# A mixture of experts on one core: second product turned, gathers six ahead, twelve experts' weights on chip

**Profiler page.** The page is one execution under the profiler, slowest core; times in us unless marked ns, Lnnn a source line. Parts: engine busy times, 40 slices in busy tenths (PEclk is TensorE's granted clock), DMA queues, the critical chain, the costliest instruction groups (busy, mean ns, idle before and its releaser), DMA issues. The chain is left out here.

```text
span 3093.1 us, 48694 instructions
## 1 busy us (share of the span) xinstructions
PE 2575.0 (83%) x14092; PEld 1769.3 (57%) x14092; DVE 1700.5 (55%) x2283; ACT 1120.5 (36%) x1306; POOL 1155.8 (37%) x899
## 2 busy tenths in 40 slices
PE   3099995889989988999971699969893699999978
PEld 1099994464655546465540699956551366566546
DVE  5822224757677676757678322238447544444457
ACT  1022223746656574755740122213341212222212
POOL 2034443657556665755640244410112112212100
PEclk8599997999999999999985799979896567667679
DMA  5167763000000000000012377740110000000001
GB/s 180 56 202 247 246 211 112 1 7 0 7 7 0 7 0 7 0 7 6 1 42 91 115 248 247 246 119 1 52 58 17 21 21 14 14 20 14 14 18 48
DMA packets 92282, 210.65 MB, mean 68 GB/s; under 512 B 9536, under 2 KB 55072, under 8 KB 79520
## 3 DMA queue, kind: packets, MB, share of 16 engines
q1 hardware_dynamic: 73760, 184.48, 16.8%
q0 software_dynamic: 18432, 25.18, 4.1%
HBM read 171.88 MB, written 41.94 MB: 69 GB/s over the span
## 5 line engine op out<-in xcount | busy, mean ns | idle before, releaser
L906 POOL TENSOR_TENSOR attn_total<-attn_total,attn_pr 128x1024 f32<-128x1024 f32 x128 | 317.3, 2479 | 29.4 <-ACT attn_pr L936 12.7
L931 ACT ACTIVATE attn_pr<-attn_pS 128x1024 f32<-128x1024 f32 x256 | 248.4, 1020 | 137.5 <-PE attn_pS L1003 137.4
L1013 PE MATMUL attn_pO<-attn_pr,attn_va 128*64 128x512 f32 x1024 | 258.2, 624 | 41.9 <-DVE attn_qk L831 40.7
L836 DVE RECIPROCAL attn_qk<-attn_pN 128x512 f32<-128x512 f32 x64 | 214.8, 3357 | 107.0 <-PE attn_pN L1022 107.0
L912 POOL TENSOR_TENSOR attn_rn<-attn_ss,const_minus_half 128x16 f32<-128x16 f32 x64 | 191.2, 3003 | 164.5 <-DVE attn_ss L804 164.1
L936 ACT ACTIVATE attn_pr<-attn_pr 128x2048 f32<-128x2048 f32 x128 | 245.1, 1915 | 10.8
L902 POOL TENSOR_TENSOR attn_total<-attn_pr 128x1024 f32<-128x1024 f32 x64 | 153.1, 2393 | 143.9 <-PE attn_pN L1022 95.8
L1750 POOL TENSOR_TENSOR mamba_scan_xe<-mamba_xs,mamba_to_end 128x512 f32 x32 | 33.5, 1046 | 446.2 <-DVE mamba_scan_y L1914 406.7
L620 PE MATMUL moe_b_pH<-moe_b_xgT,moe_b_w 128*128 128x128 f32 x1536 | 184.8, 279 | 1.3 <-ACT moe_b_xgT L651 0.8
L620 PE MATMUL moe_a_pH<-moe_a_xgT,moe_a_w 128*128 128x128 f32 x1536 | 184.6, 279 | 1.3 <-ACT moe_a_xgT L651 0.8
L620 PEld LDWEIGHTS moe_b_pH<-moe_b_xgT,moe_b_w 128*128 128x128 f32 x1536 | 178.2, 195 | 1.9 <-issue 1.9
(11 more groups left out here) (407 smaller groups left out, 5634.1 us busy)
## 6 DMA issues: line engine op xcount, KB each, us to landing
moe_a_w<-in_w SPq DMA_DIRECT2D x48, 1024.0 KB
moe_b_w<-in_w SPq DMA_DIRECT2D x48, 1024.0 KB
moe_a_w<-in_w SPq DMA_DIRECT2D x48, 256.0 KB
moe_b_w<-in_w SPq DMA_DIRECT2D x48, 256.0 KB
all_x<-x SPq DMA_DIRECT2D x16, 512.0 KB, 3.9
gz<-mamba_proj_gz SPq DMA_DIRECT2D x32, 256.0 KB, 2.0
mamba_scan_zg<-gz SPq DMA_DIRECT2D x16, 512.0 KB, 3.6
all_x<-in_x SPq DMA_DIRECT2D x8, 512.0 KB, 4.6
```

The lines of the kernel that those rows point to most:

```text
L836: dve.reciprocal(rec, pN[:].rearrange("p (t n) -> p t n", t=GT)).then_inc(rec_ready, 1)
L906: pool.tensor_tensor(total[:], total[:], pr[:, b, :, j, :], ALU.add).then_inc(added, 1)
L931: act.activation(pr[:, p % 2, :, j, :], pS[:, j % 2], ACT.Tanh).then_inc(tanh_ready, 1)
L1013: last = pe.matmul(pO[DH * v:DH * v + DH, :], va[:, j, 2 * p + v, :], pr[:, p % 2, v, j, :], start=(j == 0), stop=(j == GT - 1))
```

**Old kernel.**

| | before |
|---|---|
| median of 3 runs | 3073.83 us (3069.04 to 3089.73) |
| profiled execution, its own time | 3095.13 us |
| span of the profile | 3093.1 us |
| TensorE busy | 2575.0 us, 83% |
| VectorE busy | 1700.5 us, 55% |
| ScalarE busy | 1120.5 us, 36% |
| GpSimd busy | 1155.8 us, 37% |
| 250 to 450 us (first expert stage): TensorE busy, granted clock | 100%, 1.00 |
| 250 to 450 us: busy share of the DMA engines, rate | 0.78, 247 GB/s |

**Task.**

```python
logits = xf @ Wr.T                                   # 4096 x 48
vals, idx = jax.lax.top_k(logits.T, cap)             # cap = 128
w = jax.nn.softmax(vals, axis=-1)
xg = xf[idx]                                         # 48 x 128 x 256
h = gelu(einsum('ecd,esdm->ecsm', xg, W1) + b1)      # 4 slots of 256 hidden numbers
y = einsum('ecsm,esmk->ecsk', h, W2) + b2            # 4 slots of 64 outputs
y = y.reshape(E, cap, D) * w[..., None]
out = zeros_like(xf).at[idx.reshape(-1)].add(y.reshape(-1, D))
```

**Patch.**

- The second product is turned: W2 is now the stationary side and h the moving one, so the result is 64 outputs x 128 tokens for each slot. Slots alternate between the lower and the upper 64 partitions of PSUM. VectorE adds the bias on the way out (the bias matmul is gone), and TensorE turns the result back with two transposes (`turn_back`), before VectorE scales it as before. b2 is loaded once, for all experts.
- TensorE's order for expert e is now: second product of e, first product of e + 2, turn of e + 3, turn back of e. The turned tokens have one PSUM buffer instead of two.
- GpSimd's loop is written out for all 48 experts, with constant counts and indices taken straight from the table; the two copies per expert that put an index column in place are gone. Six gathers are ahead instead of four. For each expert GpSimd issues the gather of e + 6, then the scatter of e, then waits until that has landed.
- The ring of weights holds twelve experts instead of four; a place is freed when the second product is done. The loops of the other engines are unrolled by twelve instead of four. y keeps four buffers.

```diff
 HID = 256
 HC = SLOTS * HID // P
 YK = D // SLOTS
+YC = D // P
 CAP = int(1.5 * TOKENS / EXPERTS)
-EU = 4
+EU = 12
+GATHERS = 6
+YS = 4
 HALF = TOKENS // 2
 ROUNDS = CAP // 8
...
         w1 = s.sb("w1", [P, EU, KC, SLOTS * HID])
         w2 = s.sb("w2", [P, EU, HC, YK])
-        b2 = s.sb("b2", [1, EU, D])
+        b2 = s.sb("b2", [P, EXPERTS, YC])
         b1 = s.sb("b1", [P, EXPERTS, HC])
...
         def fetch(sp, e, u):
             sp.dma_start(w1[:, u], w1_dram[bass.ds(e, 1)].rearrange("e p c n -> p (e c) n")).then_inc(w_landed[u], 16)
             sp.dma_start(w2[:, u], w2_dram[bass.ds(e, 1)].rearrange("e p c n -> p (e c) n")).then_inc(w_landed[u], 16)
-            sp.dma_start(b2[:, u], b2_dram[bass.ds(e, 1), :]).then_inc(w_landed[u], 16)
...
                     for u in range(EU):
                         fetch(sp, u, u)
                     sp.dma_start(b1[:], b1_dram).then_inc(b1_landed, 16)
+                    sp.dma_start(b2[:], b2_dram).then_inc(b1_landed, 16)
                     if load:
                         sp.wait_ge(acc_set, 16)
...
-        slot = s.sb("slot", [P, EU], U32)
-        slot_out = s.sb("slot_out", [P, 2], U32)
-        xg = s.sb("xg", [P, EU, D])
+        xg = s.sb("xg", [P, GATHERS, D])
         xgT = s.sb("xgT", [P, 2, KC, P])
         hb = s.sb("hb", [P, 2, HC, P])
         h = s.sb("h", [P, 2, HC, P])
-        y = s.sb("y", [P, EU, D])
-        pT = s.ps("pT", [P, 2, 512])
+        y = s.sb("y", [P, YS, D])
+        yT = s.sb("yT", [P, 2, YC, P])
+        pT = s.ps("pT", [P, 512])
         pH = s.ps("pH", [P, 2, HC, P])
+        pYT = s.ps("pYT", [P, 512])
         pY = s.ps("pY", [P, 2, 512])
-        gathered = lasting.sems(name + "_gathered", EU)
+        gathered = lasting.sems(name + "_gathered", GATHERS)
         scattered = lasting.sem(name + "_scattered")
-        slot_ready, gT_psum, gT_ready = s.sem("slot_ready"), s.sem("gT_psum"), s.sem("gT_ready")
+        gT_psum, gT_ready = s.sem("gT_psum"), s.sem("gT_ready")
         h_psum, h_ready, y_psum = s.sem("h_psum"), s.sem("h_ready"), s.sem("y_psum")
+        yT_psum, yT_ready = s.sem("yT_psum"), s.sem("yT_ready")
...
@@ -567,53 +571,38 @@
             @block.gpsimd
             def _(pool):
-                def gather(u):
-                    pool.indirect_dma_start(xg[:, u, :], None, xn_dram, bass.IndirectOffsetOnAxis(slot[:, u:u + 1], 0)
-                                            ).then_inc(gathered[u], 16)
-
-                for u in range(EU):
-                    pool.tensor_copy(slot[:, u:u + 1], index[:, u:u + 1]).then_inc(slot_ready, 1)
-                    pool.wait_ge(slot_ready, u + 1)
-                    gather(u)
-                pool.tensor_copy(slot_out[:, 0:1], index[:, 0:1]).then_inc(slot_ready, 1)
-                pool.sem_inc(y_free, EU)
-
-                def step(i, u, more):
-                    e = EU * i + u
-
-                    wait_at(pool, slot_ready, 2 * e + (EU + 1) if more == EU else EXPERTS * 2 - EU + 1 + u, ready)
-                    wait_at(pool, y_ready, count(i, u, 3), ready)
-                    pool.indirect_dma_start(acc_dram, bass.IndirectOffsetOnAxis(slot_out[:, u % 2:u % 2 + 1], 0), y[:, u, :],
+                def gather(e):
+                    pool.indirect_dma_start(xg[:, e % GATHERS, :], None, xn_dram, bass.IndirectOffsetOnAxis(index[:, e:e + 1], 0)
+                                            ).then_inc(gathered[e % GATHERS], 16)
+
+                for e in range(GATHERS):
+                    gather(e)
+                pool.sem_inc(y_free, YS)
+                for e in range(EXPERTS):
+                    if e + GATHERS < EXPERTS:
+                        pool.wait_ge(gathered[e % GATHERS], 16 * (e // GATHERS) + 16)
+                        pool.wait_ge(gT_psum, e + 1)
+                        gather(e + GATHERS)
+                    pool.wait_ge(y_ready, e + 3)
+                    pool.indirect_dma_start(acc_dram, bass.IndirectOffsetOnAxis(index[:, e:e + 1], 0), y[:, e % YS, :],
                                             None, compute_op=ALU.add).then_inc(scattered, 16)
-
-                    if more:
-                        pool.tensor_copy(slot_out[:, (u + 1) % 2:(u + 1) % 2 + 1], index[:, bass.ds(e + 1, 1)]
-                                         ).then_inc(slot_ready, 1)
-                    if more == EU:
-
-                        wait_at(pool, gathered[u], 16 * i + 16, ready)
-                        pool.tensor_copy(slot[:, u:u + 1], index[:, bass.ds(e + EU, 1)]).then_inc(slot_ready, 1)
-                        wait_at(pool, slot_ready, 2 * e + (EU + 3), ready)
-                        gather(u)
-                    wait_at(pool, scattered, 16 * count(i, u), ready)
+                    pool.wait_ge(scattered, 16 * e + 16)
                     pool.sem_inc(y_free, 1)
-
             @block.tensor
             def _(pe):
                 def turn(i, u):
-                    v = u % 2
-                    wait_at(pe, gathered[u], 16 * i + 16, ready)
+                    wait_at(pe, gathered[u % GATHERS], 16 * (EU // GATHERS) * i + (16 * (u // GATHERS) + 16), ready)
+                    wait_at(pe, gT_ready, count(i, u), ready)
                     for c in range(KC):
-                        last = pe.transpose(pT[:, v, c * P:(c + 1) * P], xg[:, u, c * P:(c + 1) * P], const.ident[:])
+                        last = pe.transpose(pT[:, c * P:(c + 1) * P], xg[:, u % GATHERS, c * P:(c + 1) * P], const.ident[:])
                     last.then_inc(gT_psum, 1)
                 def hidden(i, u):
...
-                    wait_at(pe, w_landed[u], 48 * i + 48, ready)
-                    wait_at(pe, gT_ready, count(i, u), ready)
+                    wait_at(pe, w_landed[u], 32 * i + 32, ready)
+                    wait_at(pe, gT_ready, count(i, u, 2), ready)
...
+                def outer(i, u):
+                    v = u % 2
+                    wait_at(pe, h_ready, count(i, u), ready)
+                    wait_at(pe, yT_ready, count(i, u), ready)
+                    for a in range(YC):
+                        for c in range(HID // P):
+                            for half in range(2):
+                                j = (2 * a + half) * (HID // P) + c
+                                last = pe.matmul(pYT[YK * half:YK * half + YK, a * P:(a + 1) * P], w2[:, u, j, :], h[:, v, j, :],
+                                                 start=(c == 0), stop=(c == HID // P - 1))
+                    last.then_inc(yT_psum, 1)
+
+                def turn_back(i, u):
+                    v = u % 2
+                    wait_at(pe, yT_ready, count(i, u, 2), ready)
+                    wait_at(pe, y_ready, count(i, u), ready)
+                    for a in range(YC):
+                        last = pe.transpose(pY[:, v, a * P:(a + 1) * P], yT[:, v, a, :], const.ident[:])
+                    last.then_inc(y_psum, 1)
+
                 def step(i, u, more):
-                    v = u % 2
-                    if more > 0:
-                        hidden(*later(i, u, 1))
+                    outer(i, u)
                     if more > 1:
-                        turn(*later(i, u, 2))
-                    wait_at(pe, h_ready, count(i, u), ready)
-                    wait_at(pe, y_ready, count(i, u), ready)
-
-                    pe.matmul(pY[:, v, 0:D], const.ones[0:1, :], b2[:, u, :], start=True, stop=False,
-                              skip_group_check=True)
-                    for j in range(HC):
-                        q = j * P // HID
-                        last = pe.matmul(pY[:, v, q * YK:(q + 1) * YK], h[:, v, j, :], w2[:, u, j, :],
-                                         start=False, stop=(j == HC - 1), skip_group_check=True)
-                    last.then_inc(y_psum, 1)
-
+                        hidden(*later(i, u, 2))
+                    if more > 2:
+                        turn(*later(i, u, 3))
+                    turn_back(i, u)
+
+                pe.sem_inc(yT_psum, 1)
                 turn(0, 0)
+                turn(0, 1)
                 hidden(0, 0)
-                turn(0, 1)
+                hidden(0, 1)
+                turn(0, 2)
                 over_experts(pe, step)
...
                 def step(i, u, more):
+                    if more > 2:
+                        keep(*later(i, u, 3))
                     if more > 1:
-                        keep(*later(i, u, 2))
-                    if more > 0:
-                        active(*later(i, u, 1))
-
+                        active(*later(i, u, 2))
+
+                act.sem_inc(gT_ready, 1)
                 keep(0, 0)
                 keep(0, 1)
                 active(0, 0)
+                keep(0, 2)
+                active(0, 1)
                 over_experts(act, step)
...
+                def outer_biased(i, u):
+                    wait_at(dve, yT_psum, count(i, u, 2), ready)
+                    dve.sem_inc(w_free, 1)
```

(21 more changed lines are left out.)

**Estimate beforehand.** GpSimd's serial chain was to bound the expert stages: 5.1 + 1.0 + about 0.2 = 6.3 us. 96 experts x 0.1 us = 10 us gained, some 3 lost, gives 3066; sooner landings make it 3060 us, range 3015 to 3095.

**Effect.** Slower: a run takes 2.7% more time than it did.

The changed kernel is slower: 3165.02 us (median of 4 runs, 3147.64 to 3176.93) against 3081.78 us for the old one (4 runs, one more than above), a ratio of 1.0269 with a 95% interval of 1.0226 to 1.0312. In its profile the two expert stages are longer and no other stage is.

What follows compares the result with a forecast made beforehand.

Steps and rivals of the forecast that it cites:

- TensorE as the old pace: Expert stages, old kernel: TensorE never pauses and sets the pace, 6.40 us from one first product to the next.
- The second product turned: TensorE, per expert: column halves overlap, 1.4 us in place of 1.84 (bad case 1.85); whole expert 5.7, up to 6.15.
- GpSimd's chain as the new limit: Expert stages: gather now comes between a landing and the next scatter; this serial chain, not TensorE, limits at 6.3 us.
- The size of that chain: GpSimd, per expert: landing 5.1, gather 1.0 and about 0.2 between instructions, 6.3 us in all.
- The landing: GpSimd's wait until each scatter has landed: median 5.1 us after its issue, used in the chain's sum.
- a little sooner, since no gather follows it: Scatter landings in the changed kernel: somewhat shorter, taking the forecast from 3066 to 3060 us.
- The ring of twelve: Weight prefetch, expert stages: twelve prefetched experts help no step, since TensorE does not wait for them today.
- The case for a slower kernel: GpSimd's chain: landings 5.5 us behind a just issued gather, chain 6.8, about 40 us more, 3112; slower by over 1%: 0.23.
- The first sum: Whole kernel: 96 experts x 0.1 us = 10 us gained, some 3 us lost in longer pipeline ends, giving 3066 us.

**Why the prediction was wrong.**

**The main cause.** The changed kernel is slower because GpSimd issues the next gather only when the last scatter has landed and ahead of the next scatter. One turn of this chain costs the landing plus 2.2 us, and that is more than TensorE's step (6.40 us before, 5.2 now): 7.18 us for one expert were measured against 6.34 before, 79 us over both stages. With the gather put back behind the scatter, and nothing else changed, the kernel took 3031.37 us, 134 us less than the changed kernel and 1.5% less than the old one.

**TensorE as the old pace: right.** The prediction took TensorE's 6.40 us for one expert as what bounds the old kernel. With GpSimd's program in the old kernel replaced by the new one, gather ahead of the scatter or behind it, one expert stayed at 6.35.

**The second product turned: right in direction, mis-sized.** Estimated were 1.4 us for the second product in place of 1.84 and 5.7 us for the whole expert. Measured were 1.02 and 5.38, 5.2 in an undisturbed stretch. This made TensorE faster than forecast, which brought nothing, as it was no longer the limit.

**GpSimd's chain as the new limit: right.** The prediction said that gather, scatter and landing, one after the other on GpSimd, become the limit. 81 of 96 scatters waited for no data, and TensorE waited 59.6 us for gathers in the first stage.

**The size of that chain: the step that failed.** The prediction added the landing, the gather and the time between instructions: "5.1 + 1.0 + about 0.2 between instructions = 6.3 us", just under TensorE's old step, and so forecast 3060 us. The 0.2 is 1.2: 0.90 us pass from a landing to the start of the gather, and 0.30 from the gather's end to the scatter. In the turns with a gather ahead of the scatter, 41 of 47 in the first stage, 7.56 us were measured in place of 6.3. Of the missing 1.26 us these gaps are 1.0, and the rest is the landing, 7.56 - 2.2 = 5.36 us on average in place of 5.1. The six turns without a gather took 4.59 us each, which brings the average down to 7.18. The row of the old gather, from which the sum took the duration, also showed 0.78 us of idle time behind the instruction that released it; the sum left that out.

**The landing: taken as a constant, and it is not.** 5.1 us was the median of the old kernel. In the changed one it depends on when the scatter starts against the weight fetches: 4.2 and 7.0 us for two neighbours, and over the first stage a median of 6.9 us for the 17 scatters near the start of a fetch (1 us before them to 2.1 us after) against 4.1 for the other 22. With 36 of the 48 fetches of a stage left out, the landings had a median of 3.8 us (from 250 us on none took more than 3.9), and the kernel took 3044.84 us. What keeps the bad meetings going is read from one stretch of the timeline: TensorE, stopped by a late gather and then released, does two experts 5.4 us apart and frees two places; their fetches meet the next scatter, and the next gather is late again. The prediction also expected a landing "a little sooner, since no gather follows it". In the old kernel, moving only the gather ahead of the scatter did shorten the median landing from 5.6 to 4.2 us, but it also moved the fetch from 0.7 to 0.9 us before the scatter to 3.6 us behind it, so the reason given is not shown.

**A faster TensorE makes it worse.** The old kernel with GpSimd's new program, gather ahead of the scatter, took 3071.97 us, a ratio of 0.9992, since landings of 4.2 us plus 2.2 just fit its step of 6.40. With five needless products on TensorE for each expert, which bring its step in the changed kernel back to 6.3 us, that kernel took 3114.73 us, 50 us less. So the order alone did no harm in the old kernel, and the faster TensorE alone did none with the gather behind the scatter; the two together did.

**The ring of twelve brings nothing by itself: the runs agree.** The prediction expected nothing of it. With fetches only four experts ahead the changed kernel took 3172.59 us, a ratio of 1.0307 whose interval overlaps that of the changed kernel. Six gathers instead of four were not tried apart.

**The case for a slower kernel: right way, same gap.** The prediction named as its other side a chain of 6.8 us from landings of 5.5 us, and 3112 us. Its own terms, 5.5 + 1.0 + 0.2, add up to 6.7, which would be about 3103 us; and it too left out the 1.0 us between instructions. (The first sum, 3073.83 - 10 + 3, is 3067 and not 3066.)

**What to carry to other kernels.**

Before an operation is put into a serial chain of an engine, add up that chain from start to start in the trace, with the idle time in front of each instruction, and not from durations and a landing. Issue what does not depend on a landing (here the gather) inside the wait for that landing and not after it. When the engine that sets the pace gets faster, ask which chain stands just beneath it: here one of 6.4 us, which a step of 6.40 hid and a step of 5.2 did not.

**What the runs showed of the hardware.**

- Two column halves of TensorE in alternation: 16 fp32 passes with 64 columns of weights and 128 streamed took 1.02 us, 64 ns each; with 128 columns of weights and 64 streamed, 16 passes took 1.84 us, 115 ns each. The Trainium skill, page "TensorEngine Tiling (Array Packing)", section "Theoretical Speedup", gives up to 2 times where a dimension is at most 64; measured here between these two forms is 1.8.
- A scatter that adds 128 rows of 1 KB to memory lands 3.8 us after its issue with no other traffic (the last six of a stage), of which its instruction takes 1.55; from the end of the instruction 2.2 us are left. As an estimate, the fit of the Trainium skill, page "DMA: Bandwidth & Descriptors", section "Anatomy of one DMA — SWDGE (gpsimd) path", gives 2.0 + 131072 / 436000 = 2.3 us for a DMA of as many bytes. The measured 3.8 us from issue are 1.5 us more, and the measurement decides; only the part behind the instruction, 2.2 us, is near the estimate.
- On GpSimd 0.90 us passed from the landing of a scatter to the start of the gather that waited for it, and 0.30 us from the end of a gather to the start of the scatter behind it.
- A weight fetch of 1.25 MB that started between 1 us before and 2.1 us after a scatter went with a landing of 6.9 us (median of 17) in place of 4.1 (median of 22).
- TensorE's wait for a gather also cost clock. Start and end of the stretch, its length, busy time of the engines, granted clock (after the engines), DMA share and GB/s in the changed kernel, ahead of a wait that ended at 305.7 us, in it, behind it, and later:

```profile
300.00:303.00 3.00, 3.00 (x29) 2.96 (x27) 0.17 (x1) 0.52 (x1) 2.16 (x2) 1.00 0.69 243
303.00:305.70 2.70, 0.16 (x2) 0.00 (x0) 1.23 (x1) 0.00 (x0) 0.41 (x1) 0.98 0.97 313
305.70:308.60 2.90, 2.87 (x20) 2.15 (x20) 0.48 (x1) 1.33 (x2) 1.38 (x2) 0.50 0.00 0
309.00:312.00 3.00, 3.00 (x28) 3.00 (x28) 0.41 (x1) 0.00 (x0) 0.80 (x1) 1.00 0.62 188
```

After 2.6 us without a matmul the clock was 0.50 (1.2 GHz), and the second product took 1.97 us instead of 1.09, then it was back at 1.00 (2.4 GHz). This did not set the pace: GpSimd waited for no y.
